# Graph attention on one core: values in turned layout, weighted by shares that TensorE turns

### Which function is being tuned?

```python
Q = (V[src] @ Wq + bq).reshape(-1, H, HD)      # H = 8, HD = 16
K = (V[dest] @ Wk + bk).reshape(-1, H, HD)
Vv = (V[dest] @ Wv + bv).reshape(-1, H, HD)
scores = einsum('ehd,ehd->eh', Q, K) / sqrt(HD) + (E @ Wb + bb)
m = segment_max(scores, dest); ex = exp(scores - m[dest])
den = segment_sum(ex, dest); alpha = ex / den[dest]
O = segment_sum(alpha[..., None] * Vv, dest).reshape(N, H * HD) @ Wo + bo
x = layernorm(x + O)
```

### Which lines change?

The values product takes the weights as its stationary operand and the turned destination rows as the moving one, 512 columns wide, so that values come out turned. Its bias is then one number per partition, and ScalarE adds it as it copies the values to SBUF. VectorE writes each share 16 times, once for each channel of its head (sum times inverse, both broadcast). TensorE turns this wide array into PSUM, and VectorE multiplies it with the turned values, straight into the operand of the output product. ScalarE's copy of the turned product is gone. On TensorE the values product stands between keys and queries. The fix step is changed in the same way.

```diff
-            def keys_and_queries(g):
+            def keys_and_values(g):
                 pe.wait_ge(xd_turned, g + 1)
                 mm(bank[3], wk[:, :], xdT[:, g % XDT, :], start=True, stop=True).then_inc(k_mm, 1)
+                wait(pe, v_kept, g)
+                mm(bank[5], wv[:, :], xdT[:, g % XDT, :], start=True, stop=True).then_inc(v_mm, 1)
+
+            def queries_of(g):
                 pe.wait_ge(xs_turned, g + 1)
                 mm(bank[2], wq[:, :], xsT[:, g % 2, :], start=True, stop=True).then_inc(q_mm, 1)
-
-            def values(g):
-                wait(pe, hv_done, g)
-                add_bias(bank[5], 0)
-                for t in range(G):
-                    last = mm(tile(bank[5], t), tile(xdT[:, g % XDT, :], t), wv[:, :], start=False, stop=t == G - 1)
-                last.then_inc(v_mm, 1)
...
-            def turn_weighted(g):
-                pe.wait_ge(hv_done, g + 1)
+            def turn_shares(g):
+                pe.wait_ge(share_done, g + 1)
+                wait(pe, hT_done, g)
                 for t in range(G):
-                    last = tr(bank[7][:, t * P:(t + 1) * P], tile(hv[:, g % 2, :], t), ident[:, :])
-                last.then_inc(hv_T, 1)
+                    last = tr(bank[7][:, t * P:(t + 1) * P], tile(shares_wide[:, g % 2, :], t), ident[:, :])
+                last.then_inc(share_T, 1)
...
-                keys_and_queries(s)
-                values(s)
+                keys_and_values(s)
+                queries_of(s)
...
                 if edge(s - 1):
-                    turn_weighted(s - 1)
+                    turn_shares(s - 1)
                 scores(s)
...
-            def copy_weighted(g):
-                act.wait_ge(hv_T, g + 1)
-                fn(hT[:, g % 2, :], bank[7], ACT.Copy).then_inc(hv_turned, 1)
+            def keep_values(g):
+                act.wait_ge(v_mm, g + 1)
+                wait(act, hT_done, g - 1)
+                fn(vT[:, g % 2, :], bank[5], ACT.Identity, bias=bcol[:, 2:3]).then_inc(v_kept, 1)
...
                 if edge(s):
                     queries(s)
+                    keep_values(s)
...
-                if edge(s - 1):
-                    copy_weighted(s - 1)
...
             def shares(g):
+
                 dve.wait_ge(inv_done, g + 1)
-                v.tensor_tensor(per_head(share[:, :]), five(run_sum[:, g, :])[:, :, 1:G + 1], inv[:, :, :], ALU.mult)\
-                    .then_inc(share_done, 1)
-                dve.wait_ge(share_done, g + 1)
-                v.tensor_tensor(hv[:, g % 2, :].rearrange("p (q c) -> p q c", c=HD),
-                                bank[5].rearrange("p (q c) -> p q c", c=HD),
-                                share[:, :].unsqueeze(2).to_broadcast([P, G * H, HD]), ALU.mult).then_inc(hv_done, 1)
+                wait(dve, share_T, g - 1)
+                v.tensor_tensor(shares_wide[:, g % 2, :].rearrange("p (t h c) -> p h t c", h=H, c=HD),
+                                five(run_sum[:, g, :])[:, :, 1:G + 1].unsqueeze(3).to_broadcast([P, H, G, HD]),
+                                inv[:, :, :].unsqueeze(3).to_broadcast([P, H, G, HD]), ALU.mult).then_inc(share_done, 1)
+
+            def weigh_values(g):
+                dve.wait_ge(share_T, g + 1)
+                dve.wait_ge(v_kept, g + 1)
+                wait(dve, o_mm, g - 1)
+                v.tensor_tensor(hT[:, g % 2, :], vT[:, g % 2, :], bank[7], ALU.mult).then_inc(hT_done, 1)
...
                 if edge(s):
                     products(s)
+                if edge(s - 1):
+                    weigh_values(s - 1)
```

More of the change, by code:

```diff
@@ L39, in gnn_kernel @@
     XS, XD, XDT, YB, NI, NX, NO, SB, XI = 4, 8, 2, 4, 3, 3, 2, 7, 4
-    FIX_ROWS = 7
+    FIX_ROWS = 6
     EB = 7
@@ L121, in gnn_kernel @@
         w1 = sb("w1", [P, DH])
-        bcol = sb("bcol", [P, 2])
+        bcol = sb("bcol", [P, 3])
         bb_col = sb("bb_col", [P, 1])
         wb_row = early(ED)
[L125 to L128, removed]
+        bo_row, bias_rest = early(D), early(D)
+        bias_high, bias_mid = sb("bias_high", [P, D], bf16), sb("bias_mid", [P, D], bf16)
+        bias_parts = sb("bias_parts", [96, D], bf16)
         ones_bf = sb("ones_bf", [96, P], bf16)
-        bo_row = bias_rows[:, 1, :]
         a_col = sb("a_col", [P, 2])
@@ L188, in gnn_kernel @@
         inv = sb("inv", [P, H, G])
-        share = sb("share", [P, G * H])
         cap_part = sb("cap_part", [P, 2, 12 * H])
@@ L199, in gnn_kernel @@
         fix_s = sb("fix_s", [P, 4, H])
-        xf, xfT, vf, hvf, hfT = (early(D) for _ in range(5))
+        xf, xfT, vfT, shf, hfT = (early(D) for _ in range(5))
         yf, x1f = sb("yf", [P, D]), sb("x1f", [P, D])
         fst, fmv, flog, frs = sb("fst", [P, 6]), sb("fmv", [P, 2]), sb("flog", [P, 1]), sb("frs", [P, 2])
-        xd, xdT, qT, prodT, hv, hT = (ring(n, GW) for n in (XD, XDT, 1, 2, 2, 2))
+        xd, xdT, qT, prodT, vT, shares_wide, hT = (ring(n, GW) for n in (XD, XDT, 1, 2, 2, 2, 2))
         node_x1 = ring(NX, BW)
@@ L236, in gnn_kernel @@
         s_mm, v_mm, o_mm = sem("s_mm"), sem("v_mm"), sem("o_mm")
-        hv_T, hv_turned = sem("hv_T"), sem("hv_turned")
+        v_kept, share_T, hT_done = sem("v_kept"), sem("share_T"), sem("hT_done")
         node_biased, node_stats = sem("node_biased"), sem("node_stats")
@@ L242, in gnn_kernel @@
         exp_w = sem("exp_w")
-        slot_sum, sum_done, inv_done, share_done, hv_done = (
-            sem("slot_sum"), sem("sum_done"), sem("inv_done"), sem("share_done"), sem("hv_done"))
+        slot_sum, sum_done, inv_done, share_done = (
+            sem("slot_sum"), sem("sum_done"), sem("inv_done"), sem("share_done"))
         y_done, y_stats, var_done = sem("y_done"), sem("y_stats"), sem("var_done")
@@ L336, in _ @@
                              ends_of[(P - 1) * TILES:NE].rearrange("(p t) -> p t", p=1)).then_inc(lists_in, 16)
-            for c, b in enumerate((bv, bo)):
-                sp.dma_start(bias_rows[:, c, :], b.rearrange("(a d) -> a d", a=1).to_broadcast([P, D]))\
-                    .then_inc(biases_in, 16)
+            sp.dma_start(bo_row[:, :], bo.rearrange("(a d) -> a d", a=1).to_broadcast([P, D])).then_inc(biases_in, 16)
             sp.dma_start(dst_pad[0:1].rearrange("(a b) -> a b", a=1), sentinel[0:1, 0:1]).then_inc(pad_in, 16)
@@ L359, in _ @@
             sp.dma_start(w1[:, 0:D], W1).then_inc(consts_in, 16)
-            for c, b in enumerate((bq, bk)):
+            for c, b in enumerate((bq, bk, bv)):
                 sp.dma_start(bcol[:, c:c + 1], b.rearrange("(p a) -> p a", a=1)).then_inc(consts_in, 16)
@@ L512, in _, with add_bias @@
             mm, tr = nc.tensor.matmul, nc.tensor.transpose
-            def add_bias(to, k):
-                mm(to, ones_bf[:, :], bias_parts[:, k, :].unsqueeze(1).to_broadcast([96, G, D]),
-                   start=True, stop=False)
+            def add_bias(to):
+                mm(to, ones_bf[:, :], bias_parts[:, :].unsqueeze(1).to_broadcast([96, G, D]), start=True, stop=False)
             def turn_dst(g):
@@ L547, in scores @@
                 last.then_inc(s_mm, 1)
-            def turn_weighted(g):
-                pe.wait_ge(hv_done, g + 1)
+            def turn_shares(g):
+                pe.wait_ge(share_done, g + 1)
+                wait(pe, hT_done, g)
                 for t in range(G):
-                    last = tr(bank[7][:, t * P:(t + 1) * P], tile(hv[:, g % 2, :], t), ident[:, :])
-                last.then_inc(hv_T, 1)
+                    last = tr(bank[7][:, t * P:(t + 1) * P], tile(shares_wide[:, g % 2, :], t), ident[:, :])
+                last.then_inc(share_T, 1)
             def outputs(g):
-                pe.wait_ge(hv_turned, g + 1)
-                add_bias(bank[6], 1)
+                if g == 0:
+                    pe.wait_ge(prep_dve, 1)
+                    pe.wait_ge(prep_act, 3)
+                add_bias(bank[6])
+                pe.wait_ge(hT_done, g + 1)
                 for t in range(G):
@@ L570, in rows_of @@
                 last.then_inc(rows_mm, 1)
-            pe.wait_ge(consts_in, 16 * 11)
+            pe.wait_ge(consts_in, 16 * 12)
             pe.wait_ge(built, 4)
@@ L599, in _ @@
             pe.wait_ge(fix_act, 1)
-            mm(bank[0][:, 0:P], ones_bf[:, :], bias_parts[:, 0, :], start=True, stop=False)
-            mm(bank[0][:, 0:P], xfT[:, :], wv[:, :], start=False, stop=True).then_inc(fix_pe, 1)
-            turn_weighted(GROUPS - 1)
+            mm(bank[0][:, 0:P], wv[:, :], xfT[:, :], start=True, stop=True).then_inc(fix_pe, 1)
+            turn_shares(GROUPS - 1)
+            pe.wait_ge(v_kept, GROUPS)
             tr(bank[5][0:H, 0:P], slot(run_sum[:, GROUPS - 1, :], G), ident[:, :]).then_inc(fix_pe, 1)
+            pe.wait_ge(fix_dve, 1)
             tr(bank[3][:, 0:H], max_row[:, 0:P], ident[0:H, 0:H]).then_inc(fix_pe, 1)
@@ L608, in _ @@
             pe.wait_ge(fix_dve, 5)
-            tr(bank[1][:, 0:P], hvf[:, :], ident[:, :]).then_inc(fix_pe, 1)
-            pe.wait_ge(fix_act, 5)
```

(39 more changed lines are left out.)

### Where does the old version spend its time?

One profiled execution on the slowest core, in us unless ns is written; L12 is line 12 of the kernel. 1 busy time (PEld: TensorE's weight loads), 2 busy tenths in 40 slices (PEclk: granted clock), 3 DMA queues, 4 the chain that ended last, 5 costly groups with the idle time before them and its releaser, 6 DMA issues.

```text
span 1068.6 us, 14260 instructions
## 1 busy us (share of the span) xinstructions
PE 674.8 (63%) x3263; PEld 453.1 (42%) x3263; DVE 800.5 (75%) x3700; ACT 707.4 (66%) x2048; POOL 761.2 (71%) x803
## 2 busy tenths in 40 slices
PE   0667777778677886788464666566564656656530
PEld 0445555556556664556354555455531112111110
DVE  4899999989897996987766664666647777777750
ACT  4669999999798987988423454344536666666650
POOL 6777777777777777775177777677726777777775
PEclk9889998998897888989667686778868776687765
DMA  6467686866778566774348778777832232323210
GB/s 199 150 200 244 220 274 215 273 213 210 240 224 257 188 214 210 241 232 176 124 140 272 255 234 245 269 241 243 264 129 88 86 95 86 91 89 93 85 35 26
DMA packets 81899, 196.84 MB, mean 184 GB/s; under 512 B 19818, under 2 KB 21887, under 8 KB 81804
## 3 DMA queue, kind: packets, MB, share of 16 engines
q1 hardware_dynamic: 56630, 148.29, 42.4%
q0 software_dynamic: 25184, 47.65, 15.0%
HBM read 122.71 MB, written 77.22 MB: 187 GB/s over the span
## 4 chain that ended last, share of the span: by engine, by line
POOL 39%; issue 17%; DVE 14%; ACT 10%; PE 9%; DMA 9%; SPq 1%; POOLq 0%; DVEq 0%; ACTq 0%
POOL xs L468 19%; POOL h_res L468 17%; DMA src_b<-src_t 6%; DVE node_out L1220 5%; ACT xsT L800 4%; POOL out_dram L472 3%; DVE nst L1250 3%; PE psum L622 2%; DVE match L932 2%; PE psum L568 2%; DMA out_dram<-yb,at_last 2%; PE psum L630 2%; PE psum L569 2%; ACT yb L661 2%; ACT xsT L779 1%
## 5 line engine op out<-in xcount | busy, mean ns | idle before, releaser
L472 POOL DMA_INDIRECT out_dram<-yb,at_last x196 | 194.8, 994 | 81.7 <-issue 53.9
L468 POOL DMA_INDIRECT xs<-x_all,row_tab x196 | 187.8, 958 | 65.4 <-issue 56.2
L468 POOL DMA_INDIRECT xs<-in_x,src_tab x196 | 187.9, 959 | 61.6 <-issue 59.5
L468 POOL DMA_INDIRECT h_res<-in_x,dst_tab x196 | 185.6, 947 | 59.7 <-issue 59.7
L661 ACT ACTIVATE h_res<-node_in,shift,rstd 128x128 f32<-128x128 f32 (+1 forms) x392 | 155.7, 485 | 0.3 <-DVE shift L1053 0.3
L646 PE MATMUL psum<-node_out,ident_inv 128*128 128x512 f32 x98 | 76.7, 874 | 95.1 <-DVE node_out L1220 95.1
L779 ACT ACTIVATE xsT<-psum 128x512 f32<-128x512 f32 x49 | 29.3, 597 | 154.0 <-PE psum L630 153.9
L1220 DVE SCALAR_TENSOR_TENSOR node_out<-node_out,same_prev,xsT 128x128 f32<-128x128 f32 x196 | 69.2, 353 | 51.3 <-ACT xsT L800 38.4
L661 ACT ACTIVATE yb<-psum,shift,rstd 128x128 f32<-128x128 f32 x196 | 73.7, 456 | 44.8 <-DMA out_dram<-yb,at_last 27.0
L568 PE MATMUL psum<-diff_high,reach 128*128 128x197 bf16 x196 | 54.3, 319 | 69.7 <-DVE row_tab L940 69.2
L622 PE MATMUL psum<-w,xsT 128*128 128x129 f32 x392 | 69.8, 332 | 33.7 <-ACT xsT L779 33.7
(11 more groups left out here) (258 smaller groups left out, 1815.5 us busy)
## 6 DMA issues: line engine op xcount, KB each, us to landing
x1d_in<-x_all SPq DMA_DIRECT2D x98, 256.0 KB, 3.9
node_in<-in_x SPq DMA_DIRECT2D x48, 512.0 KB, 4.3
x_all<-h_res SPq DMA_DIRECT2D x48, 512.0 KB, 5.4
out_dram<-node_out SPq DMA_DIRECT2D x48, 512.0 KB, 4.0
x_all<-yb SPq DMA_DIRECT2D x49, 256.0 KB, 2.5
src_b<-src_t SPq DMA_DIRECT2D x49, 256.0 KB, 7.4
node_in<-x_all SPq DMA_DIRECT2D x24, 512.0 KB, 6.1
h_res<-in_edge_attr SPq DMA_DIRECT2D x7, 784.0 KB
```

Of the source, the lines that this page charges most:

```text
L468: return pool.indirect_dma_start(out=to, out_offset=None, in_=table, in_offset=bass.IndirectOffsetOnAxis(ap=idx, axis=0))
L472: return pool.indirect_dma_start(out=table, out_offset=bass.IndirectOffsetOnAxis(ap=idx, axis=0), in_=rows, in_offset=None, bounds_check=l ...
```

### What were the times without the change?

| what | value |
|---|---|
| median time | 1072.48 us |
| profiled execution | 1070.31 us, span 1068.6 us |
| busy over the span | PE 674.8, DVE 800.5, ACT 707.4, POOL 761.2 us |
| busy from 120 to 240 us | PE 92.33, DVE 110.97, ACT 113.50, POOL 91.03 us (96 gathers) |
| busy from 240 to 360 us | PE 93.15, DVE 105.01, ACT 105.87, POOL 90.74 us (97 gathers) |
| one gather, 440 to 480 us | 0.94 us, then 0.30 us of issue |
| mean from 240 to 340 us | copy of weighted values, ACT L709: 577 ns; biased copy, ACT L699: 687 ns |
| the same | small share product, DVE L997: 217 ns; weighing, DVE L1000: 692 ns |
| the same | PE waited 10.1 us in all for destination gathers at L521 |

### Did it help?

New time over old: 1.0203, so slower.

The changed kernel took 1092.12 us (median of nine runs, 1087.35 to 1098.62) against 1071.38 us for the kernel before (ten runs): a ratio of 1.0203, with a 95% interval of 1.0175 to 1.023. It is slower by some 21 us. The profiled execution took 1090.66 us and spans 1088.9 us.

The account below looks back on a forecast made before the run. The prediction took the compute loop, grown to 9.8 us per group, to overtake GpSimd's 9.98 us gathers through late-start extras: some 16 us at group 46, plus 1.5, minus about 1, forecast as 1088 us, range 1074 to 1094.

Parts of the forecast that it names:

- GpSimd as the limit, with some 26 us to spare: First half, before: gathers at 9.98 us per group set the pace; compute alone would reach group 46 at 463, not 489.0 us.
- the loop becomes 8.84 + 0.85 + 0.1 = 9.8 us: Compute loop per group: 8.84 us before, 0.85 us ScalarE wait for later queries, 0.1 us dearer biased copy.
- the forecast for group 46: First half: compute alone reaches group 46 at 37.3 + 46 x 9.8 + about 17 = 505 us, some 16 us later.
- That the place of the values product is the cost: TensorE: values between keys and queries start queries at about 307.2 instead of 306.30 us; ScalarE waits some 0.85 us.
- VectorE stays under the loop: VectorE per group: gains about 0.4 us (one 0.69 us product more, the small share product less), staying under 9.8 us.
- The last groups and the epilogue: After group 46: the last two groups add 1.5 us; the epilogue, weighing no longer queued on ScalarE, returns about 1 us.
- The strongest way to the other side: Query wait hidden, loop under 9.3 us, GpSimd sets pace, shorter epilogue: 1071.5 us; chances: faster 0.07, within 0.2% 0.13.

### Why was the prediction right in time and side, and where its mechanism failed?

**The main cause.** The changed kernel became slower (1092.12 against 1071.38 us) because TensorE's clock falls to half in about every second group. The turned layout leaves TensorE longer without work in each group: at full clock it was busy for 6.38 of 9.29 us, where it had been for 6.89 of 8.84 us. Keys, values and queries stand in a row ahead of ScalarE's query copy, and ScalarE waits for them with its next work ready, so products at half clock lengthen the loop: 4.79 us for the three instead of 2.86 us. At full clock the changed loop takes 9.29 us per group, under GpSimd's 9.98 us, so that GpSimd would still have set the pace; in groups that begin at half clock it takes 11.04 us. With TensorE's waits filled by products nobody reads, and nothing else changed, the clock from 120 to 240 us rose from 0.75 to 0.99 and the time fell from 1092.12 to 1076.61 us: 15.5 of the 20.7 us. Three such products per group in the kernel before changed nothing (1071.96 us). The two levels are the ones that the Trainium skill gives ("TensorE: Matmul & The Clock Gate", "Part 1: The HAM clock gate"). The same page of the Trainium skill, section "A second HAM failure mode: psum-queue depth-cycling", tells of another kernel, whose clock swings because of short idle stretches between groups of matmuls. This trace agrees: from 240 to 340 us the waits ahead of keys and scores were 1.8 us at most, and the granted clock swung between 1.00 and 0.50. With both this effect and the second one below out of the way, the turned layout took 1072.98 us, no less than the kernel before, because GpSimd's gathers then set the pace again (GpSimd is 37% of the chain that ended last).

**GpSimd as the limit, with some 26 us to spare.** The prediction said that gathers set the pace before, and that compute alone would reach group 46 at 463 us instead of 489 us. That gathers set the pace held: once the average step passed their 9.98 us, GpSimd left the chain (39% to 4% of the span). The 463 us is an estimate that no run measured.

**The step that failed: "the loop becomes 8.84 + 0.85 + 0.1 = 9.8 us".** The prediction added a delay of the queries and a dearer copy to the 8.84 us that a group took before, and assumed full clock throughout. Values behind keys did delay queries, but by 0.47 us, not 0.85: queries started 1.83 us after keys instead of 1.36, since 512-wide products issued back to back start 0.86 to 0.97 us apart, where the sum took the 1.13 us of a single record. With the 0.1 us for the dearer copy this would give 9.4 us; a group took 9.29 us at full clock. The rest came from something the prediction did not have: the half clock, which adds 1.75 us in every second group. Between groups 4 and 46 the step was (507.01 - 81.93) / 42 = 10.12 us on average. Two errors of opposite sign, a delay taken too large and a clock left out, brought the forecast for group 46 to 505 us, against 507.01 us measured. That the time came so close is luck: with the mechanism that was forecast, at full clock, the kernel took 1076.61 us. A small slip besides: 1072.48 us and the named terms, 16, 1.5 and -1 us, add up to 1089 us, not 1088.

**That the place of the values product is the cost.** This follows from the same step, and it fell. With values moved behind queries, the changed kernel took not less but 1109.7 us: TensorE waited over 2 us ahead of keys in most groups, and in 42 of 49 the queries ran at a granted clock of 0.62 or less. With the clock held by filling, that order steps in 9.22 us and the original one in 9.29 us, so at full clock the order is worth 0.07 us.

**VectorE stays under the loop.** The prediction gave VectorE 0.4 us more per group and no part in the loss. This held, closely: with the clock held by filling, VectorE was busy for 114.77 of 120 us and the step was 9.29 us; in the changed kernel itself it had time to spare, at 106.76 of 120 us.

**The last groups and the epilogue.** The prediction added 1.5 us for the last two groups and took back 1 us behind them. From group 46 to the last group the kernel needed 20.1 us instead of 15.8, a growth of 4.3 us, as one of the two steps ran at half clock. From the last group's queries to the scatter that ends the first half it needed 23.1 instead of 24.0 us: that 1 us did come back.

**The strongest way to the other side.** The prediction gave it as a loop under 9.3 us, GpSimd setting the pace and 1071.5 us. At full clock the loop is just that, 9.29 us; the half clock closed this way. With the clock held by filling, the time was 1076.61 us and not 1071.5, and a second effect is in that rest.

**The second effect.** A gather that begins while VectorE makes the wide share product, with both inputs in SBUF, takes longer. In the changed kernel, the 61 gathers that overlap it by over 0.1 us took 1.035 us on average, 1.113 us where the product had begun first and 0.944 us where the gather had; those that met neither it nor the attribute product, the other large product with both inputs in SBUF, took 0.949 us. All gathers together took 5.8 us more than before, and the last gather started 5.8 us later than before (504.15 against 498.34 us), although GpSimd never waited. In the kernel as changed the loss was hidden behind the slower compute loop. With values behind queries and the clock held by filling it set the time: 1086.96 us. When, besides, the inverses lay in PSUM, so that the wide product read only one input from SBUF, gathers that overlapped it took 0.945 instead of 1.098 us, and the time fell to 1072.98 us. The Trainium skill ("SBUF — State Buffer", "Who interferes with whom") says that an instruction of VectorE with two SBUF inputs contends with a GpSimd instruction that reads SBUF, and one with at most one such input, outside the modes that use two ports, doesn't. This pair of runs agrees with it. All gathers together took 14.5 us less. Some 8.0 us of this go with the wide product. Another 3.5 us go with the attribute product, which was not changed, but during which only 13 gathers began instead of 29: a change of rhythm that the edit was not aimed at. The rest is spread over gathers that met neither. In the changed kernel with filled waits and its own order, 49 gathers that overlapped the wide product took 1.024 us on average. Against 0.946 us for those that met neither product this is 3.8 us, an estimate for nearly all of the 4.0 us by which its last gather starts late; the inverses were not moved to PSUM in that order.

### What carries over to other kernels?

Taking work off an engine that isn't the limit can make the kernel slower where that engine's short stretches still stand in the critical loop. Before counting on it, look at the granted clock during the products that others wait for, which the mean of the stretch can hide, and at the engine's waits inside one period, and price the products in the loop at both levels. Where GpSimd issues gathers without a gap, also look at which products of VectorE read both inputs from SBUF while it does, and whether one of them can lie in PSUM.

### What did the runs show of the hardware that was not expected?

- TensorE went from 2.4 to 1.2 GHz inside a loop whose waits ahead of keys and scores were 1.8 us at most, and it was busy for 100.57 of 120 us, more than before (92.33 us). A high busy share in this stretch was no sign of a good clock: part of it is the half clock itself.
- The clock made the order of two products matter the wrong way round: with values behind queries and a longer single wait ahead of keys (2.2 us) the kernel took 17.6 us more than with two shorter waits, though its mean clock from 120 to 240 us was higher (0.84 against 0.75). The slow part fell on the products that ScalarE waits for.
- A GpSimd gather grew from 0.94 to 1.14 and 1.23 us where it began during a VectorE product of two SBUF inputs; one that had begun before such a product kept its 0.94 to 0.96 us on average. It added up to 13.8 us over 390 gathers, with no wait shown in any view; it is seen only in the duration of the gathers (0.988 against 0.952 us on average).
